# GpSimd's order of issue in an expert stage: token-row fetches and block-row fetches alternate from the 28th pair of blocks on instead of the 36th

### What does this kernel compute?

```python
logits = xf @ Wr + expert_bias
top_v, top_i = jax.lax.top_k(logits, K)                # K = 2 of E = 8
probs = jax.nn.softmax(top_v, axis=-1)
rw = jnp.zeros_like(logits).at[jnp.arange(T)[:, None], top_i].set(probs)
gate = jnp.einsum('td,edf->tef', xf, Wg)
up = jnp.einsum('td,edf->tef', xf, Wu)
h = jax.nn.silu(gate) * up
eo = jnp.einsum('tef,efd->ted', h, Wd)
out = jnp.einsum('te,ted->td', rw, eo)
out = out + jax.nn.silu(xf @ Sg) * (xf @ Su) @ Sd
```

### What was edited?

The number of pairs that are fetched before the first `collect` falls from 36 to 28. So 12 instead of 4 fetches alternate with collects. No instruction is added or taken away, and the order on the other engines is as before.

```diff
-            ahead = ALL_PAIRS - 4
+            ahead = ALL_PAIRS - 12
             for q in range(ahead):
                 fetch(q)
             for m in range(TILES):
                 collect(m)
                 if m < ALL_PAIRS - ahead:
                     fetch(ahead + m)
                 if m >= 5 and m % GT == 1:
                     root(m // GT - 1)
             root(GROUPS - 1)
```

### What did one profiled run look like?

How to read it: one execution, slowest core, us unless ns; L and a number is a source line. 1 busy time by engine, 2 the same in 40 slices (tenths; PEclk the granted TensorE clock), 3 DMA queues, 4 the chain that set the end, 5 groups by cost and what they waited for, 6 DMA issues and landing times. The chain is left out here.

```text
span 2425.8 us, 47771 instructions
## 1 busy us (share of the span) xinstructions
PE 2143.1 (88%) x16481; PEld 1490.7 (61%) x16481; DVE 1790.1 (74%) x4156; ACT 1448.3 (60%) x3273; POOL 1340.9 (55%) x1309
## 2 busy tenths in 40 slices
PE   5879999999999988889996799999968998998797
PEld 2555656565656566567873466666736776777655
DVE  5999999999999999235277587877565555566545
ACT  6778888888888876322440245544446667655522
POOL 2888878797979796305764244544462332321402
PEclk8869999999999999889998799988589998999899
DMA  6544444545454444043656434322020000000400
GB/s 210 165 146 163 146 163 137 166 132 170 137 166 141 161 140 142 24 135 94 198 156 110 84 72 72 72 54 54 2 81 8 24 20 17 22 19 17 122 10 10
DMA packets 163151, 240.37 MB, mean 99 GB/s; under 512 B 27137, under 2 KB 78466, under 8 KB 162786
## 3 DMA queue, kind: packets, MB, share of 16 engines
q1 hardware_dynamic: 154018, 215.55, 30.2%
q0 software_dynamic: 7872, 21.51, 3.5%
q10 hardware_dynamic: 1024, 0.26, 0.1%
HBM read 180.30 MB, written 29.36 MB: 86 GB/s over the span
## 5 line engine op out<-in xcount | busy, mean ns | idle before, releaser
L534 POOL TENSOR_TENSOR ma_seen<-ma_state,ma_cs 128x1024 f32<-128x1024 f32 x256 | 602.4, 2364 | 180.9 <-DVE ma_state L1301 167.1
L1301 DVE TENSOR_TENSOR_SCAN ma_state<-ma_decay,ma_last,ma_drive 128x512 f32<-128x512 f32 x512 | 629.4, 1275 | 4.9 <-ACT ma_decay L1049 4.9
L1049 ACT ACTIVATE ma_decay<-ma_dt,ma_a_neg 128x512 f32<-128x512 f32 x512 | 338.8, 711 | 0.8 <-DVE ma_dt L1391 0.6
L1288 DVE TENSOR_TENSOR ma_drive<-ma_weight,ma_bs 128x512 f32<-128x512 f32 x512 | 328.9, 694 | 0.0
L770 PEld LDWEIGHTS ma_acc<-ident,ma_seen 128*128 128x128 f32 x2048 | 246.2, 148 | 114.0 <-POOL ma_seen L534 60.4
L770 PE MATMUL ma_acc<-ident,ma_seen 128*128 128x128 f32 x2048 | 275.5, 285 | 43.2 <-POOL ma_seen L534 43.1
L2683 DVE CUSTOM_DVE_ANT_0 sw_score<-sw_score,both_band 128x256 f32<-128x256 f32 (+1 forms) x512 | 197.5, 448 | 73.6 <-PE sw_score L2497 60.7
L2621 ACT ACTIVATE sw_prob<-sw_turned 128x512 f32<-128x512 f32 (+1 forms) x256 | 135.5, 581 | 188.2 <-PE sw_turned L2511 166.8
L2419 POOL TENSOR_SCALAR_AFFINE_SELECT sw_prob<-sw_prob 128x512 f32<-128x512 f32 x128 | 84.3, 659 | 220.4 <-ACT sw_prob L2621 220.4
L3640 ACT ACTIVATE li_score<-li_score,li_nmax 128x192 f32<-128x192 f32 (+2 forms) x288 | 110.8, 385 | 51.2 <-DVE li_nmax L3858 48.5
L1640 POOL DMA_INDIRECT both_wide<-token_rows,moe_listu x80 | 78.6, 982 | 78.4 <-DVE moe_listu L2061 54.4
(11 more groups left out here) (655 smaller groups left out, 5266.0 us busy)
## 6 DMA issues: line engine op xcount, KB each, us to landing
ma_bs<-bc_rows SPq DMA_DIRECT2D x256, 256.0 KB, 3.3
ma_cs<-bc_rows SPq DMA_DIRECT2D x256, 256.0 KB, 3.3
ma_h<-kept_taps SPq DMA_DIRECT2D x28, 256.0 KB, 4.3
expert_rows<-both_kh SPq DMA_DIRECT2D x27, 256.0 KB, 2.7
both_wide<-both_kh SPq DMA_DIRECT2D x28, 192.0 KB, 4.2
both_wide<-both_qh SPq DMA_DIRECT2D x20, 256.0 KB, 4.5
token_rows<-X SPq DMA_DIRECT2D x2, 2048.0 KB, 10.9
x_rows<-X SPq DMA_DIRECT2D x1, 4096.0 KB, 14.8
```

What stands on the lines that cost most here:

```text
L534: g.tensor_tensor(out=seen[n % RR][:, :, :], in0=state[n % SR][:, :, :], in1=each(cs[n % CR][:, :], 2), op=ALU.mult).then_inc(S["seen_full ...
L1049: a.activation(decay[s % DR][:, :], dt[:, m, :], ACT.Exp, scale=a_neg[:, m, k:k + 1]).then_inc(S["decay_done"], 1)
L1288: v.tensor_tensor(out=drive[mm][:, :], in0=weight[mm][:, :], in1=bs[n % CR][:, :], op=ALU.mult).then_inc(S["drive_done"], 1)
L1301: v.tensor_tensor_scan(state[n % SR][:, mm, :], decay[s % DR][:, :], drive[mm][:, :], last[:, k, m:m + 1], ALU.mult, ALU.add).then_inc(S[" ...
```

### What were the times without the change?

| | us |
|---|---|
| median of three runs (lowest, highest) | 2415.32 (2401.56, 2425.5) |
| the profiled execution, its time and its span | 2427.48, 2425.8 |
| TensorE busy from 1200 to 1250 (clock 1.00) | 50.00 of 50.00 |
| TensorE busy from 1262 to 1300 (clock 1.00) | 38.00 of 38.00 |
| TensorE busy from 1300 to 1340 (clock 0.71) | 11.53 of 40.00 |
| GpSimd idle before its `root` at 1295.71, waiting for VectorE | 16.12 |
| busy over the span: TensorE, VectorE, ScalarE, GpSimd | 2143.1, 1790.1, 1448.3, 1340.9 |

### What did the forecast say?

It took TensorE, one pair every 3.25 us, to set the pace where the change acts. About 18 us of loop delay plus perhaps 1 us for the last collects gave 2415 + 19 = 2434; it predicted 2435 us, between 2421 and 2450.

### What happened to the run time?

Run time went up by 0.73%.

The change makes the kernel slower: 2427.2 us (median of 20 runs, 2418.3 to 2446.95) against 2408.02 us before (20 runs, 2401.56 to 2431.9), 19.2 us more, a ratio of 1.0073 with a 95% interval of 1.005 to 1.0096. Single runs of one kernel differ by as much as the change is worth, and there is one trace of each kernel. So the traces are compared by the expert stage alone, from GpSimd's first fetch of token rows to its first instruction of the next stage: 233.99 us before (1107.64 to 1341.63) and 253.45 us after (1112.61 to 1366.06), **19.46 us more**.

A forecast was written before the change was run, and what follows sets the result against it.

The forecast's parts named there:

- That TensorE sets the pace there and any late pair costs in full: From 1200 to 1250 us TensorE is busy without a gap at clock 1.00, one pair of blocks every 3.25 us.
- That the first collect starts at the same time and GpSimd idles from 1180.6 to 1201.7: The first collect, after twenty stored pairs, stays at 1201.66; GpSimd idles before it with twelve pairs still to fetch.
- That the fetches behind it come at one pair in 5.0 us, the last one starts at 1262.5, and pairs wait from pair 31 on: Behind the first collect each pair costs four issues, 5.0 us; pair 39's fetch, the 48th issue, starts at about 1262.5.
- That the loop is held up 18 us, with 1 us for the last block rows: Pair 39's rows land at 1266.1, wanted at 1248.1: about 18 us; the first half's last collects add perhaps 1 us.
- That the delay passes to the end: Behind the loop TensorE is busy without a gap until 1300, so the delay reaches the end: 2415 + 19 = 2434.
- The strongest way to no loss: Work behind the loop is held by collects, not TensorE; GpSimd's 16 us wait absorbs the delay; time stays at 2416.
- The time, 2435 us: Whole kernel: 2435 us, between 2421 and 2450; faster by over 1% 0.03, within 1% 0.62, slower by over 1% 0.35.
- That a gappy TensorE may lose clock: In the held-up loop, a TensorE with gaps may also lose clock, which would add more; no size given.

### Why was the prediction right, and where it was too narrow?

**The main cause.** GpSimd works through one list in order, at 1.25 us for each indirect fetch, two for a pair of blocks. With 28 pairs fetched ahead and not 36, its list runs into the first collect (the first gather of block rows) 20 us earlier, and that one waits until 20 pairs of block rows are stored, at a time which the change does not move. GpSimd idles there for 20.90 us (1.39 before), and 16 more issues stand behind it, 16 x 1.25 = 20.0 us. From pair 31 on each of TensorE's turns of token rows waits for its fetch, and the last turn comes 19.2 us late. The expert stage grew by 19.46 us, from 233.99 to 253.45, and the kernel from 2408.02 to 2427.2 us. With 12 of the issues behind the wait left out the stage fell by 14.99 us, 12 x 1.25 = 15.0; with rows of half the length and all issues kept it stayed at 19.02 us over before.

- *That TensorE sets the pace there and any late pair costs in full.* Right: TensorE turned a pair every 3.25 us without a gap before, and behind the loop it is busy 45.00 of 45.00 us after.
- *That the first collect starts at the same time and GpSimd idles from 1180.6 to 1201.7.* Right: the collect starts at 1201.17 on the time scale of before (4.97 us, by which the stage begins later in the trace after, taken off), after 20.90 us of idle time.
- *That the fetches behind it come at one pair in 5.0 us, the last one starts at 1262.5, and pairs wait from pair 31 on.* Right: 5.00 us where no other operation comes between, 1267.90 - 4.97 = 1262.93, and pair 31 is the first of nine that wait.
- *That the loop is held up 18 us, with 1 us for the last block rows.* The sum came out, two of its terms a little off. The turn of the last pair is 19.2 us late: its fetch started 0.4 us later than forecast, and from issue to turn the rows took 1272.25 - 1267.90 = 4.35 us, where the sum had put the median landing of 3.6. The last block rows cost no wait of VectorE in the loop; from the last turn to the end of the stage it took 93.81 us and 93.53 before, 0.3 more and not 1.
- *That the delay passes to the end.* Right: the stage ends 19.46 us late. The strongest way to no loss, that GpSimd's wait of 16 us behind the loop takes the delay up, did not come about: that wait is 16.10 us after.
- *The time, 2435 us.* It is 7.8 us above the measured 2427.2, and nearly all of that is the base: the prediction started from 2415, a median of three runs, and over 20 runs the kernel before takes 2408.02. The step, 20 us (19 in the sum), is close to the measured 19.2.
- *That a gappy TensorE may lose clock.* Not with the change: the granted clock is 1.00 from 1200 to 1280, with TensorE busy 64.77 of 80 us. It did in two other orders of the list, with all 12 fetches right behind the first collect and with 8 alternating and not 12, at a cost of about 1.3 and 1.7 us.

**What was too narrow** is the reason given for the size: that each pair costs 5.0 us against 3.25. It is how the delay comes out in this order of issue and no more. With the 12 fetches in one run behind the first collect, at 2.5 us a pair, no turn waited for token rows, and the stage was 20.75 us over before by one wait of VectorE for block rows, 21.62 us. With the fetches of 8 pairs alternating with collects, and not of 12, where by that reason there was nothing to lose, the stage was 6.50 us longer, about 1.7 of them by a fall of the clock. The prediction counted the block rows as a rider of 1 us; they and the token rows are one list. The sum of its issues behind the wait comes within 1 us of the loss where 16 issues or 4 were added (20.0 us against 19.46, 20.75 and 19.02; 5.0 against 4.47). With 8 added it gives too much, 10.0 against 6.50, as rows that are fetched early have a lead that is used up first.

The Trainium skill, "Perfetto Trace Analysis", section "DMA Instruction — SWDGE (GPSIMD)", says that such an instruction's time in the profile ends when GpSimd's cores have written the descriptors, and not when the data has moved. The rows here agree: a fetch of token rows was busy 0.95 us and its rows landed 3.5 us after the issue; with rows of half the length it kept its 0.95 us and its spacing of 1.25 us, while the landing was 3.0 us.

### What carries over to other kernels?

When an engine that works through a list in order meets a wait whose time is fixed elsewhere, ask what it could have issued ahead of it: here all that was moved behind the wait was paid at the engine's issue rate, once its lead was used up. Count that list as a whole (issues behind the wait times the issue time) and not by the consumer that seems to starve; here another order only changed which consumer it was. The count is a first estimate: take off the lead that the rows have. Before the change the rows of pair 28 were fetched 32 us ahead of their turn (1180.57 against 1212.38). That lead was no waste, since it kept the list short where it mattered.

### What did the runs show of the hardware that was not expected?

- A gather of 128 rows by GpSimd costs 1.25 us of its list (0.95 busy, 0.30 between) at 1 KB rows and at 512 byte rows alike.
- The clock fell after a long stop, and after short ones in some runs and not in others. With the fetches of all 12 pairs right behind the first collect TensorE was busy 1.17 of 18 us; in the next stretch its granted clock was 0.50, the 1.2 GHz level, and a turn took 1.06 us where the others took 0.60. From 1250 on it was 1.00 again, 2.4 GHz. The rows are stretches of that run (the granted clock is the third number from the end):

```profile
1224.00:1242.00 18.00, 1.17 (x6) 0.69 (x4) 0.66 (x2) 0.46 (x2) 13.47 (x15) 0.66 0.54 118
1242.00:1246.00 4.00, 2.42 (x9) 2.23 (x10) 3.52 (x10) 0.60 (x1) 3.08 (x4) 0.50 0.37 106
1246.00:1250.00 4.00, 4.00 (x21) 3.46 (x21) 3.02 (x11) 1.58 (x3) 3.37 (x4) 0.90 0.55 159
1250.00:1270.00 20.00, 20.00 (x112) 17.79 (x111) 14.75 (x41) 9.83 (x19) 14.67 (x16) 1.00 0.57 169
```

  With the gaps of the change (the longest waits 2.38 and 2.42 us) it stayed at 1.00. With rows of half the length, whose gaps were alike, it fell once, after a wait of 2.31 us, to 0.66 from 1260 to 1262 and 0.50 from 1262 to 1264. With fetches of 8 pairs alternating with collects it fell once, after a wait of 2.45 us, to 0.57 from 1240 to 1244.
- The four 256 KB loads of the next stage's weights landed in 2.8, 3.4, 3.8 and 4.8 us after, where no gather was under way when they were issued, and in 5.9, 6.2, 6.6 and 8.7 us before, where gathers were issued right before and after them. That the gathers are the reason is not shown. Nothing waited for the loads.
